# Graph attention over 4096 nodes: feature-major stage one, diagonal clears among the loads, activations fetched chunk by chunk

## The edit

- Stage one gets a second, feature-major copy of x (x_t, 2 MB more). TensorE subtracts each node's mean by a product with cmat, the identity less 1/128, ScalarE clears negatives, the products follow, and the inverse deviation is multiplied in when the result is kept. The turns and the normalised tiles h0 are gone. Statistics go in three batches (groups 0 and 1, 2 to 4, 5 to 7), the products' banks in three pairs. The small weights are loaded on ScalarE's queue; x is laid out by groups in HBM.
- The mask loads start after the seventh group of x, not the eighth. GpSimd clears the diagonal of chunk 0 after issuing load 17 and of chunk 1 after load 26, the other two after the last load.
- h1 is fetched back chunk by chunk: the first three chunks once TensorE has done their score sums, the last at the end of all. h1 lies chunk-major in HBM.
- The warming products that nothing reads are 12 at the start, where there were 20, and 14 in the middle of stage one fall away.

```diff
-def graph_layers(nc, x, adj_b, w0, w0_t, att_src, att_dst, gat_w, gat_w_t, gat_a,
+def graph_layers(nc, x, x_t, adj_b, w0, w0_t, att_src, att_dst, gat_w, gat_w_t, gat_a,
...
-    FIRST = 3
+    EDGES = (0, 2, 5, NG)
...
-    h1_d = nc.dram_tensor("h1_d", (P, T, F), F32).ap()
+    h1_d = nc.dram_tensor("h1_d", (NG // 2, P, 2 * Q, F), F32).ap()
...
-                h0 = sb("h0", [P, 2, Q, F], F32, a_scope)
+                cmat = sb("cmat", [P, P], F32, a_scope)
...
+        xts = h2[:, :, :, :].rearrange("p t s f -> p (t s f)").bitcast(F32)
...
-            return bank[2 + 2 * (q % 2) + k][:, 0:2 * (F + 3)].rearrange("p (t f) -> p t f", f=F + 3)
+            return bank[2 + 2 * (q % 3) + k][:, 0:2 * (F + 3)].rearrange("p (t f) -> p t f", f=F + 3)
 
         def batch(b):
 
-            return slice(0, FIRST * Q) if b == 0 else slice(FIRST * Q, T)
+            return slice(EDGES[b] * Q, EDGES[b + 1] * Q)
+
+        def batch_of(q):
+            return sum(q >= e for e in EDGES[1:])
...
         @block.sync
         def _(sp):
-            sp.dma_start(xs[:, 0:Q, :], x[:, 0:Q, :]).then_inc(x_in[0], 16)
-            sp.dma_start(w0_s[:, :], w0).then_inc(w0_in, 16)
-            sp.dma_start(w0tu[:, 0:F], w0_t).then_inc(w0_in, 16)
-            sp.dma_start(att_s[:, 0:1], att_src.rearrange("a f -> f a")).then_inc(w0_in, 16)
-            sp.dma_start(att_s[:, 1:2], att_dst.rearrange("a f -> f a")).then_inc(w0_in, 16)
-            for q in range(1, NG):
-                rows = slice(q * Q, (q + 1) * Q)
-                sp.dma_start(xs[:, rows, :], x[:, rows, :]).then_inc(x_in[q], 16)
+            def rows8(c):
+                sp.dma_start(xg[:, :, :].rearrange("p (g k) f -> p g (k f)", g=2),
+                             x[2 * c:2 * c + 2].rearrange("g p k f -> p g (k f)")).then_inc(xg_in, 16)
+
+            for q in range(NG):
+                sp.dma_start(xts[:, q * CW:(q + 1) * CW], x_t[q]).then_inc(xt_in[q], 16)
+                sp.dma_start(xs[:, q * Q:(q + 1) * Q, :], x[q]).then_inc(x_in[q], 16)
             sp.dma_start(gwt[:, :, :], gat_w_t.rearrange("h g f -> g h f")).then_inc(weights_in, 16)
             with nc.allow_non_contiguous_dma(reason="three short vectors"):
                 sp.dma_start(ga[:, :], gat_a[:, 0:F, 0].rearrange("h f -> f h")).then_inc(weights_in, 16)
-            sp.dma_start(xg[:, :, :], x[:, tiles8(0), :]).then_inc(xg_in, 16)
+            rows8(0)
...
-                sp.dma_start(h1_d[:, tiles8(c), :], h1_of[c]).then_inc(h1_stored, 16)
+                sp.dma_start(h1_d[c], h1_of[c]).then_inc(h1_stored, 16)
                 if c == 0:
                     sp.wait_ge(x1_kept, 16)
                 if c + 1 < C1:
-                    sp.dma_start(xg[:, :, :], x[:, tiles8(c + 1), :]).then_inc(xg_in, 16)
+                    rows8(c + 1)
...
+            def h1_back(k):
+                rows = slice(k * Q2, (k + 1) * Q2)
+                sp.dma_start(h1f[:, rows, :], h1_d[k]).then_inc(h1_in[k], 16)
+
+            sp.wait_ge(h1_stored, 16 * (C1 - 1))
+            for k in range(C1 - 1):
+                sp.wait_ge(part_summed, k + 1)
+                h1_back(k)
+
...
             sp.wait_ge(sums_done, 1)
-            for k in range(4):
-                rows = slice(k * Q2, (k + 1) * Q2)
-                sp.dma_start(h1f[:, rows, :], h1_d[:, rows, :]).then_inc(h1_in[k], 16)
+            h1_back(C1 - 1)
...
-            pool.wait_ge(x_in[NG - 1], 16)
+            pool.wait_ge(x_in[NG - 2], 16)
             for n in range(G1):
                 load_mask(n)
-            for n in range(G1, C1 * G1):
-                load_mask(n)
-
             whole = mask[:, :, :, :]
-            pool.wait_ge(const_ready, 4)
-            for c in range(C1):
+
+            def clear(c):
                 blocks = bass.AP(tensor=whole.tensor, offset=whole.offset + (c * T + c * Q2) * TB,
                                  ap=[whole.ap[0], [TB + P, Q2], [1, P]])
                 pool.wait_ge(w_done, (c + 1) * T)
                 pool.tensor_tensor(blocks, blocks, off[:, :].unsqueeze(1).to_broadcast([P, Q2, P]), ALU.mult,
                                    saturate=False)\
                     .then_inc(cleared, 1)
+
+            pool.wait_ge(const_ready, 4)
+            for n in range(G1, C1 * G1):
+                load_mask(n)
+                if n == 2 * G1 + 1:
+                    clear(0)
+                if n == 3 * G1 + 2:
+                    clear(1)
+            clear(2)
+            clear(3)
 
...
-            def norm(q):
-                act.wait_ge(norm_ready, 1 if q < FIRST else 2)
-                if q >= 2:
-                    act.wait_ge(turned, q - 1)
-                for k in range(2):
-                    t = q * Q + k
-                    act.activation(h0[:, q % 2, k, :], xs[:, t, :], ACT.Identity, bias=shift[:, t:t + 1],
-                                   scale=rstd[:, t:t + 1]).then_inc(h0_act, 1)
-
             def copy(q):
-                act.wait_ge(turned, q + 1)
+                act.wait_ge(centered, q + 1)
                 if q >= 2:
                     act.wait_ge(h_done, q - 1)
                 act.activation(h0t[:, q % 2, :], bank[q % 2], ACT.Relu).then_inc(h0t_ready, 1)
 
             def keep(q):
                 act.wait_ge(h_done, q + 1)
-                act.activation(hx[:, q * Q + 2:q * Q + 4, :], projected(q, 1), ACT.Copy).then_inc(kept_act, 1)
-
+                act.wait_ge(rstd_ready, batch_of(q) + 1)
+                for k in range(2):
+                    t = q * Q + 2 + k
+                    act.activation(hx[:, t, :], projected(q, 1)[:, k, :], ACT.Copy, scale=rstd[:, t:t + 1])\
+                        .then_inc(kept_act, 1)
+
+            act.dma_start(w0_s[:, :], w0).then_inc(w0_in, 16)
+            act.dma_start(att_s[:, 0:1], att_src.rearrange("a f -> f a")).then_inc(w0_in, 16)
+            act.dma_start(att_s[:, 1:2], att_dst.rearrange("a f -> f a")).then_inc(w0_in, 16)
+            act.dma_start(w0tu[:, 0:F], w0_t).then_inc(w0_in, 16)
+            copy(0)
             root(0)
-            norm(0)
-            for q in range(1, NG):
-                if q == FIRST:
-                    root(1)
-                norm(q)
-                copy(q - 1)
-                if q >= 2:
-                    keep(q - 2)
-            copy(NG - 1)
-            keep(NG - 2)
-            keep(NG - 1)
+            copy(1)
+            copy(2)
+            keep(0)
+            copy(3)
+            keep(1)
+            root(1)
+            copy(4)
+            keep(2)
+            copy(5)
+            keep(3)
+            root(2)
+            copy(6)
+            keep(4)
+            copy(7)
+            for q in range(5, NG):
+                keep(q)
...
-                m, s, root, inv = mean[:, rows], var[:, rows], std[:, rows], rstd[:, rows]
+                s, root, inv = var[:, rows], std[:, rows], rstd[:, rows]
                 step(v.reciprocal(inv, root))
                 step(v.scalar_tensor_tensor(inv, s, 0.25, inv, ALU.mult, ALU.mult))
                 step(v.tensor_tensor(root, root, inv, ALU.add))
-                step(v.reciprocal(inv, root))
-                return v.scalar_tensor_tensor(shift[:, rows], m, -1.0, inv, ALU.mult, ALU.mult)
+                return v.reciprocal(inv, root)
...
-                inverse(batch(b)).then_inc(norm_ready, 1)
-
-            def norm(q):
-                if q in (0, FIRST):
-                    v.wait_ge(norm_ready, 1 if q < FIRST else 2)
-                if q >= 2:
-                    v.wait_ge(turned, q - 1)
-                for k in range(2, Q):
-                    t = q * Q + k
-                    v.tensor_scalar(h0[:, q % 2, k, :], xs[:, t, :], mean[:, t:t + 1], rstd[:, t:t + 1],
-                                    ALU.subtract, ALU.mult).then_inc(h0_dve, 1)
+                inverse(batch(b)).then_inc(rstd_ready, 1)
 
             def keep(q):
                 v.wait_ge(h_done, q + 1)
-                v.tensor_copy(hx[:, q * Q:q * Q + 2, :], projected(q, 0)).then_inc(kept, 1)
+                v.wait_ge(rstd_ready, batch_of(q) + 1)
+                rows = slice(q * Q, q * Q + 2)
+                v.tensor_tensor(hx[:, rows, :], projected(q, 0),
+                                rstd[:, rows].unsqueeze(2).to_broadcast([P, 2, F + 3]), ALU.mult).then_inc(kept, 1)
...
             v.memset(ones3[:, :], 1.0).then_inc(const_ready, 1)
             v.memset(w0tu[:, F:F + 1], 0.0)
+            v.wait_ge(id_ready, 2)
+            v.tensor_scalar(cmat[:, :], ident[:, :], 1.0 / F, None, ALU.subtract).then_inc(center_ready, 1)
+            count(0)
             v.wait_ge(u_done, 1)
-            v.tensor_copy(w0tu[:, F + 1:F + 3], bank[6][:, 0:2]).then_inc(u_ready, 1)
-            for q in range(FIRST):
-                count(q)
+            v.tensor_copy(w0tu[:, F + 1:F + 3], bank[2][:, 0:2]).then_inc(u_ready, 1)
+            count(1)
             spread(0)
-            count(FIRST)
+            count(2)
             scale(0)
```

(93 more changed lines are left out.)

## The computation

```python
def reference(x, adj, ...):
    h = jnp.maximum(_layernorm(x, axis=-1), 0.0)          # x 4096 x 128, adj 4096 x 4096 of 0 and 1
    x = x + _L0_gnn_ref(h, adj, L0_gnn_W, L0_gnn_attn_src, L0_gnn_attn_dst)
    h = jnp.maximum(_layernorm(x, axis=-1), 0.0)
    x = x + _L1_gnn_ref(h, adj, adj, L1_gnn_gat_W, L1_gnn_gat_a, ...)
    return x

def _L0_gnn_ref(x, adj, W, attn_src, attn_dst):
    h = x @ W.T
    a_src = (h * attn_src).sum(axis=-1)
    a_dst = (h * attn_dst).sum(axis=-1)
    scores = a_src[None, :] + a_dst[:, None]
    mask = (adj > 0).astype(h.dtype)
    s = jnp.where(scores > 0, scores, 0.2 * scores) * mask
    e = jnp.exp(s - jnp.max(s, axis=1, keepdims=True)) * mask
    w = e / (jnp.sum(e, axis=1, keepdims=True) + 1e-08)
    return jax.nn.elu(w @ h)

def _L1_gnn_ref(h, node_adj, edge_adj, gat_W, gat_a, ...):
    node_adj_norm, edge_adj_norm = (a - jnp.diag(jnp.diag(a)) for a in (node_adj, edge_adj))
    edge_output = _gru_cell(node_adj_norm @ h, h, ...)
    edge_support = sum(_gat_head(h, node_adj_norm, edge_adj_norm, gat_W[i], gat_a[i]) for i in range(3)) / 3
    node_output = _gru_cell(edge_support, h, ...)
    return de[:, None] * edge_output + dn[:, None] * node_output   # de, dn: the two diagonals

def _gat_head(h, node_adj, edge_adj, W, a):
    hW = h @ W
    hp = (node_adj > 0).astype(hW.dtype) @ hW
    ...                                                            # scores from hp, softmax over the edges
    return att * edge_adj @ hW
```

## Where the time went without the edit

| what | before |
|---|---|
| time, median of three runs | 398.43 us (397.54 to 399.23) |
| the profiled execution's own time | 398.77 us |
| span of its slowest core (core 2) | 396.9 us |
| spans of the eight cores | 391.7 to 396.9 us |
| TensorE busy | 369.6 us, 93% |
| VectorE / ScalarE / GpSimd busy | 308.2 / 286.0 / 43.7 us |
| main loop on TensorE (L1056), 2048 instructions | 232.8 us busy, 3.0 us idle before |
| stage one, products (L976), 64 instructions | 8.9 us busy, 284 ns each |
| stage one, turns (L966), 32 instructions | 5.1 us busy, 283 ns each |
| a group's four statistics (L642) | 0.87 to 1.1 us |
| moments, root and inverse of the first batch | from 10.13 to 12.8 us, statistics of 0.87 us among them |
| exponent sums on TensorE (L1128) | start 303.38 us, 2.32 us |
| core 2, 180 to 190 us: granted clock by halves | 1.00, then 0.73 |
| TensorE busy from 180 to 190 us, cores 0, 2, 4 | 7.47, 7.46, 8.39 us |

### One profiled run, no edit

One profiled execution on the slowest core, in us unless ns is written; L12 is line 12 of the kernel. 1 busy time (PEld: TensorE's weight loads), 2 busy tenths in 40 slices (PEclk: granted clock), 3 DMA queues, 4 the chain that ended last, 5 costly groups with the idle time before them and its releaser, 6 DMA issues.

```text
span 396.9 us, 8633 instructions; the slowest of 8 cores (391.7 to 396.9 us)
## 1 busy us (share of the span) xinstructions
PE 369.6 (93%) x3649; PEld 336.1 (85%) x3649; DVE 308.2 (78%) x524; ACT 286.0 (72%) x377; POOL 43.7 (11%) x53
## 2 busy tenths in 40 slices
PE   5899999999999999997999999999998999978981
PEld 5798999999999999997999999999455677867740
DVE  2957777677988777899876899874946999999815
ACT  1488767666788976884896778893543899999941
POOL 1501001111010100104002000002301000050000
PEclk9999999999999999999899999999999999999997
DMA  6999999999999999999999970030998000000000
GB/s 134 202 74 85 115 131 85 83 85 86 85 84 114 85 115 105 83 86 86 111 102 127 86 66 2 2 104 3 297 257 227 16 2 2 0 2 2 2 2 26
DMA packets 24631, 33.36 MB, mean 84 GB/s; under 512 B 3952, under 2 KB 13712, under 8 KB 24592
## 3 DMA queue, kind: packets, MB, share of 16 engines
q0 software_dynamic: 12864, 20.97, 57.7%
q1 hardware_dynamic: 11728, 11.83, 11.3%
HBM read 76.29 MB, written 2.38 MB: 198 GB/s over the span
## 4 chain that ended last, share of the span: by engine, by line
PE 60%; DVE 16%; ACT 13%; issue 5%; DMA 4%; SPq 1%; DVEq 0%; ACTq 0%
PE banks L1056 50%; ACT mask L568 8%; DVE w L785 4%; DMA mask<-h_d 2%; ACT mask L560 2%; DMA xs<-in_x 2%; PE banks L1037 2%; DVE mask L874 2%; DVE oe L732 2%; PE banks L976 1%; DVE full L868 1%; ACT rel L521 1%; PE banks L1174 1%; DVE stats L642 1%; PE banks L1024 1%
## 5 line engine op out<-in xcount | busy, mean ns | idle before, releaser
L1056 PE MATMUL banks<-hx,w 128*128 128x129 f32 x2048 | 232.8, 276 | 3.0 <-DVE w L785 2.8
L1056 PEld LDWEIGHTS banks<-hx,w 128*128 128x128 f32 x2048 | 231.3, 193 | 3.6 <-DVE w L785 3.2
L785 DVE SCALAR_TENSOR_TENSOR w<-rel,scal,mask 128x1024 f32<-128x1024 f32 x127 | 162.5, 1285 | 39.9 <-PE banks L1056 38.9
L521 ACT ACTIVATE rel<-rrow,scal 128x1024 f32<-128x1024 f32 x96 | 117.3, 1235 | 32.5 <-DVE w L785 32.2
L568 ACT ACTIVATE mask<-mask,kb 128x512 int16<-128x512 bf16 x84 | 53.8, 708 | 3.9 <-DVE mask L888 3.8
L1174 PEld LDWEIGHTS banks<-mask 128*128 128x128 bf16 x768 | 45.1, 97 | 12.9 <-issue 5.9
L1174 PE MATMUL banks<-mask 128*128 128x129 f16 x768 | 51.0, 220 | 4.6 <-ACT mask L568 3.6
L521 ACT ACTIVATE rel<-banks,scal 128x1024 f32<-128x1024 f32 x31 | 37.2, 1204 | 14.7 <-DVE w L785 14.7
L365 POOL DMA_DIRECT2D mask<-in_adj_b x32 | 23.0, 725 | 155.0 <-DMA mask<-in_adj_b 143.3
L888 DVE TENSOR_TENSOR mask<-m,est 128x2048 bf16<-128x2048 bf16 x23 | 29.1, 1263 | 0.0
L874 DVE TENSOR_TENSOR mask<-full,mask 128x512 f16<-128x512 f32 x24 | 17.6, 735 | 2.5 <-ACT mask L560 2.5
(11 more groups left out here) (214 smaller groups left out, 268.8 us busy)
## 6 DMA issues: line engine op xcount, KB each, us to landing
mask<-in_adj_b POOLq DMA_DIRECT2D x32, 512.0 KB, 53.6
m<-mask POOLq DMA_DIRECT2D x4, 1024.0 KB, 9.4
xs<-in_x SPq DMA_DIRECT2D x8, 256.0 KB, 6.9
xg<-in_x SPq DMA_DIRECT2D x4, 512.0 KB, 12.2
mask<-h_d SPq DMA_DIRECT2D x4, 512.0 KB, 9.4
rrow<-r_d SPq DMA_DIRECT2D x3, 512.0 KB, 12.1
h_d<-h SPq DMA_DIRECT2D x3, 512.0 KB, 10.7
h_d<-rel SPq DMA_DIRECT2D x1, 512.0 KB, 6.2
```

What stands on the lines that cost most here:

```text
L521: act.activation(rel[:, k % 2, :], rrow[:, c % 2, :] if c else wide, ACT.Relu, bias=nes[:, j:j + 1], scale=es2[:, j:j + 1]).then_inc(rel_d ...
L785: v.scalar_tensor_tensor(w[:, k % SLW, :], rel[:, k % 2, :], es[:, j:j + 1], mask[:, c, j, :], ALU.add, ALU.mult).then_inc(w_done, 1)
L1056: last = pe.matmul(acc[c % 2][it // PER][:, at:at + F1], w[:, k % SLW, it * P:(it + 1) * P], hx[:, j, 0:F1], start=j == 0 and it % PER == ...
```

## Forecast, written ahead of the run

Before the loop, the chain of x loads, statistics and TensorE's turns and products was taken as the bound, inside it TensorE; gains of 3.5 + 3 + 0.5 = 7 us gave 391.5 us, range 388 to 395.5 us.

## On the chip

The edit saved 1.2% of the run time.

| what | before | after |
|---|---|---|
| time, median | 398.8 us | 393.8 us (393.46 to 394.54) |
| ratio, 95% interval | | 0.988 (0.985 to 0.992) |
| the profiled execution's own time | 398.77 us | 393.46 us |
| span of its slowest core | 396.9 us (core 2) | 391.6 us (core 3) |
| spans of the eight cores | 391.7 to 396.9 us | 389.7 to 391.6 us |

The kernel is about 4.7 us faster (393.8 us against 398.5 us, the median of 21 later runs of the kernel before), and the table says where: the loop starts 4.1 us earlier, and it is no shorter, although the clears were spread.

What follows compares the result with a forecast made beforehand.

Steps and rivals of the forecast that it cites:

- Stage one: Before the main loop: products no longer wait for statistics, so keeps end near 26.5 us despite 2.1 MB more; gain 3.5 us.
- Clears: In the main loop: the first two diagonal clears, about 58 us apart instead of back to back, gain 3 us.
- two w tiles of lead should cover each: In the main loop: a lead of two w tiles hides each separate clear from TensorE; part of the 3 us gain.
- Tail: After the loop: h1 comes back before g_all is ready, removing a 1.07 us wait, of which about 0.5 us counts.
- The way to slower: In stage one: fewer warming products and load gaps halve TensorE's clock, products end 8.5 us later, about 403.5 us; slower 0.05.

## Looking back

### Why the prediction was right in direction and range, and where it missed

The forecast was 391.5 us, a gain of 7 us, within 388 to 395.5 us; the kernel took 393.8 us, about 4.7 us less than before. **The main cause of the gain: the main loop starts 4.1 us earlier in the mean of the eight cores (30.8 instead of 34.9 us), because stage one's results are kept by 24.8 instead of 29.2 us.** The loop itself is no shorter (240.35 us, before 240.0 us), and there the forecast missed.

- **Stage one, forecast 3.5 us: right in its mechanism, a little small.** The step was that products no longer wait for statistics, and that sixteen loads instead of eight, at 0.94 us each, would let the keeps end near 26.5 us. The loads came faster: the sixteenth was to land near 21.4 us and landed at 18.7 to 19.9 us, and the queues moved 302 GB/s from 8 to 18 us. What follows the last load took 5.4 us, as forecast (5.1 us). A group took TensorE 1.75 us. The loop started 4.1 us earlier on average, 2.6 to 5.4 us from core to core. With the clears left together behind the last load, the new stage one took the kernel from 398.5 to 395.3 us, a gain of 3.2 us.
- **Clears, forecast 3 us: right alone, wrong in company.** With the old stage one kept and only the clears and the fetch changed, the time fell from 398.5 to 395.5 us, and the loop from 240.0 us to 237.0 us on every core. With the new stage one the loop stayed at 240.35 us. Two readings behind the 3 us were off. The prediction said that core 2 lost about 4 us to the pair of clears and cores 0 and 4 less; core 0 lost 4.2 us (a wait of 2.53 us, then a granted clock of 0.66 from 185 to 190 us), as core 2 did (4.4 us), and only core 4 less (2.1 us). The mean over the cores was 2.9 us, so the 3 us stands, as a mean and not by this reading. And the VectorE instruction held for 4.84 us takes 0.42 us alone, not 0.55 us.
- **The step that failed is "two w tiles of lead should cover each", and with it the plain sum of the parts.** That lead is whole only while the masks are early. On core 3 the first mask was there 8.1 us ahead of the loop before, and 0.4 us ahead after: the loop moved 3.6 us forward, and the first mask 4.1 us back, because 2.1 MB more of x is loaded and most of it goes ahead of the masks. No run takes the extra bytes away alone, so this share is read from the trace and not tested. The mask loads land about 6.4 us apart and are used up in 7.3 us (four tiles at 1.82 us), so the lead grows back slowly, and a load of other data throws it back again (9.85 us between the third and the fourth landing). VectorE waited up to 3.75 us for one mask on that core. And GpSimd issues loads and clears in one order, so late loads pushed the clears back, the first by 3.7 us and the second by 6.1 us, from a chunk's last tiles onto the drains of the next. **The main cause of the shortfall: the earlier loop start used up the masks' lead, and the loop took 240.35 us instead of 237.0 us.** Of these 3.3 us the changed kernel's trace puts 1.7 us on the first masks and 1.6 us on the two early clears. Two runs bear it out. Started 4 us later by unread products, with the masks as before, the changed kernel's loop took 237.6 us and lost nothing to the masks. Without any clears it took 237.8 us and the kernel 392.6 us.
- **Tail, forecast 0.5 us: nothing.** The step was that the fetch of h1 held VectorE 1.07 us behind g_all; that wait stood on one core of eight. With all fetches put back at the end, the stretch from loop end to the first attention product took 31.5 us, with the early ones 31.9 us.
- **The way to slower, TensorE at half its clock in stage one: did not come.** Core 3's granted clock was 1.00 in every stretch up to 56 us, the full 2.4 GHz, though only twelve unread products opened the stage. It was not far off: with only the fetch of h1 put back, core 4 had a granted clock of 0.57 from 10 to 14 us. In the loop the clock fell behind a late mask: on core 7 TensorE waited 2.0 us for one w, and from 55 to 59 us, right behind it, the granted clock was 0.57.

The sum that fits: 4.1 us from the start, 3.0 us from the clears, less 3.3 us given back, is 3.8 us on the mean core, whose span fell by 3.6 us in the two profiled executions. The slowest core gains more, 5.3 us of span, as the spread of the spans shrank from 5.2 to 1.9 us. In pairs, the new stage one on top of the other two parts is worth 1.7 us (395.5 to 393.8 us), less than half of the 4.1 us by which it starts the loop.

The times of single kernels have intervals of about 1 us to either side, so that the parts don't add up is better read from the spans, as means over the eight cores and all runs of each kernel: 394.2 us before, 391.7 us with the clears and the fetch alone, 391.3 us with stage one and the fetch alone, 390.4 us with all. Apart the parts gain 2.5 and 2.9 us, together 3.8 us.

The rows of the kernel before and of the changed one show a VectorE instruction held while clears run: 4.84 us instead of 0.42 us beside two clears of 2 us, 3.48 us instead of 1.28 us beside one. The Trainium skill, "SBUF — State Buffer", section "Who interferes with whom", says that a VectorE instruction with two inputs in SBUF contends with a GpSimd instruction that reads SBUF. The traces agree, as rel and mask, the inputs of w, and both operands of L732 (oe) lie in SBUF. In these rows VectorE's instruction has the earlier start (91.45 against 91.82 us) and is still the one that is held.

Of the masks' pace: 32 loads of 512 KB are float32 in HBM and 8-bit on chip, so each reads 2.1 MB, in all 67 of the 78.4 MB on the profile's page; 2.1 MB in 6.4 us is 328 GB/s with the DMA engines fully busy. The Trainium skill, "DMA: Bandwidth & Descriptors", section "Specifications", puts the limit of HBM for one core near 358 GB/s; the trace agrees, in that this pace lies below it. So 2.1 MB more of x is as much reading as one whole mask load, which could have been seen before the change was run.

### What to carry to other kernels

When a stage is made to end earlier, ask what its successor eats and when that arrives: a stream that was 8 us early is a buffer, and both the extra bytes ahead of it and the earlier start draw on it. Gains of parts that draw on one lead don't add; by the times the parts were worth 3.0 us and 3.2 us apart and 4.7 us together. Read a wait on all cores before you price it, and look at the order in which one engine issues its work: a clear behind a late load is itself late.

### What the runs showed that was not expected

- The loop's length without any disturbance is 237.0 us on each of eight cores, to 0.1 us; every excess over it in the kernel before and the changed one, 1.6 to 4.7 us, lay at the clears and at the first masks, with the spells of a lower clock behind those waits.
- Eighteen unread products, placed before the loop, brought a gap of 0.4 to 3.9 us on TensorE some 270 us later, at a line that the edit didn't touch, with no releaser in the profile. With the lower clock behind it, it cost more than the 1.3 us by which the loop ended later. On each core it ends 1.3 to 1.6 us after a packet of instructions has landed; that this is its cause is not shown.
- A small copy of 24 columns took 2.15 us beside a clear, against 0.19 us alone: what it lost went by the length of the GpSimd instruction (2.02 us), not by its own.
